# Three expert stages sorted by expert in 256-row blocks, with the experts held in SBUF

### What does this kernel compute?

```python
# layer 0: top 2 of 8 experts, each 128 -> 512 -> 128
xe = xe.at[idx1, pos1].add(xt * keep1[:, None])
xe = xe.at[idx2, pos2].add(xt * keep2[:, None])
h = jax.nn.gelu(jnp.einsum('ecd,edf->ecf', xe, W1) + b1[:, None, :], approximate=False)
ye = jnp.einsum('ecf,efd->ecd', h, W2) + b2[:, None, :]
out = ye[idx1, pos1] * (w1 * keep1)[:, None] + ye[idx2, pos2] * (w2 * keep2)[:, None]
...
# layer 1: top 1 of 8, and a dense branch rW1, rW2 for every token
moe_out = jnp.einsum('te,etd->td', oh, ye) * gate_val
rm = jax.nn.gelu(xt @ rW1 + rb1, approximate=False) @ rW2 + rb2
ff = moe_out * coef[:, 0:1] + rm * coef[:, 1:2]
...
x = x + 0.5 * _L0_ffn_ref(_layernorm(x, axis=-1), ...)   # stage ("moe", ALL): 16 tiles of 128 tokens
x = x + _L0_attn_ref(_layernorm(x, axis=-1), ...)
x = x + 0.5 * _L0_ffn_ref(_layernorm(x, axis=-1), ...)   # stage ("moe", OWN): the own batch, 8 tiles
x = x + 0.5 * _L1_ffn_ref(_layernorm(x, axis=-1), ...)   # stage ("l1", FULL): 8 tiles
```

### Which lines change?

Both expert stages of layer 0 use the sorted scheme too, with two rows for each token: 32 tiles of rows make 16 blocks of 256 and 23 pairs over all tokens, 16 tiles make 8 blocks and 15 pairs in the own batch. The eight experts of a layer (4 MB) lie in one SBUF tile, W_all, 32 KB on each partition, over memory that the attention stages use; the first two experts are loaded while attention still runs, the others after it. TensorE and VectorE read an expert at an offset that they load from a table into a register. The copy of the experts in DRAM and the ring are gone. Tokens land in four buffers instead of two and are turned two blocks ahead instead of one. Small work (capacity, coefficients, biases) moves beside the pairs. In layer 1 the second dense unit moves behind the pairs. Some clearing of buffers by GpSimd moves from the start of the kernel to the ends of the sorted stages.

```diff
@@ -115,12 +115,22 @@
         self.sub = width // P
         self.blocks = self.rows // self.sub
         self.pairs = self.blocks + EXPERTS - 1
         self.dense = len(quads(tiles)) if layer else 0
-        self.slot0 = 1 if layer else 0
+        self.head = 1 if layer else 0
+        nq = len(quads(tiles))
+        work = [("keep", 0), ("keep", 1)] if not layer else []
+        work += [("coefs", q) for q in range(nq)]
+        if layer:
+            work += [("b2", q) for q in range(nq)]
+        if tiles is ALL:
+            work += [("a1", 0), ("bias", 0)]
+        self.side = dict(enumerate(work, 1))
     def slot(self, p):
-        return (p + self.slot0) % W_RING
+        return (p + self.head) % 2
 def offsets(cols):
...
@@ -353,7 +363,15 @@
         a1_w = sb("a1_w", [P, 4, DIM])
+        resident_only = ExitStack()
+        W_all = resident_only.enter_context(nc.sbuf_tensor("W_all", [P, EXPERTS * 2 * FFN], F32))
+        resident_only.close()
...
-            def by_expert(st):
+            def load_experts(layer, first, stop):
+                w1, w2 = d[f"L{layer}_ffn_W1"], d[f"L{layer}_ffn_W2"]
+                for e in range(first, stop):
+                    at = e * 2 * FFN
+                    sp.dma_start(W_all[:, at:at + FFN], w1[e]).then_inc(expert_in[e], 16)
+                    sp.dma_start(W_all[:, at + FFN:at + 2 * FFN].rearrange("p (c o) -> p c o", c=FC),
+                                 w2[e].rearrange("(c p) o -> p c o", p=P)).then_inc(expert_in[e], 16)
...
-            experts(0, ALL, 0, 2)
-            for dst, src in LOADS[VECTORS:]:
-                sp.dma_start(dst, src).then_inc(loaded, 16)
+            load_experts(0, 0, EXPERTS)
             for kind, arg in PLAN:
-                if kind == "moe":
-                    if arg is OWN:
-                        sp.wait_ge(mem_taken, 3 * NT)
-                    experts(0, arg, 0 if arg is OWN else 2)
-                    n.xn += len(quads(ALL))
-                    if arg is ALL:
-                        build_experts()
-                    continue
-                stacks(arg)
-                n.xn += len(quads(arg.normed))
-                if arg is FULL:
-                    by_expert(BY_EXPERT)
-                elif kind == "l1":
-                    experts(1, arg.out_tiles)
+                if kind == "moe" and arg is ALL:
+                    by_expert(SORTED_ALL, len(quads(ALL)))
+                elif kind == "moe":
+                    sp.wait_ge(mem_taken, 3 * NT)
+                    load_experts(0, 0, 2)
+                    sp.wait_ge(o_free, n.o + 2)
+                    load_experts(0, 2, EXPERTS)
+                    by_expert(SORTED_OWN, len(quads(ALL)))
+                elif arg is FULL:
+                    sp.wait_ge(y_done, n.u + 2)
+                    load_experts(1, 0, 2)
+                    stacks(arg)
+                    n.xn += len(quads(arg.normed))
+                    load_residual()
+                    sp.wait_ge(o_free, n.o + 2)
+                    load_experts(1, 2, EXPERTS)
+                    by_expert(SORTED_FULL, len(quads(arg.out_tiles)))
+                else:
+                    stacks(arg)
...
+                n.token_quads += len(quads(st.tiles))
+                pool.wait_ge(tokens_stored, 16 * n.token_quads)
...
                 pool.wait_ge(ids_ready, n.pairs)
-                tokens(0)
-                weights(1)
-                tokens(1)
-                weights(2)
-                base = n.u + st.dense
-                if st.dense:
-                    pool.wait_ge(y_done, base + 2)
-                weights(3)
+                for b in range(LANDING):
+                    tokens(b)
+                base = n.u + st.head
                 for p in range(st.pairs):
-                    if p + 2 < st.blocks:
+                    if p + LANDING < st.blocks:
                         pool.wait_ge(x_split, n.xs + st.dense + p + 1)
-                        tokens(p + 2)
-                    if p + W_RING < st.pairs:
-                        pool.wait_ge(y_done, base + p + 3)
-                        weights(p + W_RING)
+                        tokens(p + LANDING)
                     b = p - (EXPERTS - 1)
                     if b >= 0:
                         pool.wait_ge(y_free, base + p + 3)
                         spread_rows(b)
-                n.u = base + st.pairs
+                n.u += st.dense + st.pairs
                 n.xs += st.dense + st.blocks
+                n.rows_in_sum += 16 * st.rows
+                if st.tiles is ALL:
+                    pool.wait_ge(row_out, n.rows_in_sum)
+                    clean_stacks()
+                clean_values()
             for kind, arg in PLAN:
                 if kind == "moe":
-                    n.xn += len(quads(ALL))
-                    n.u += len(quads(arg)) * EXPERTS
-                    n.xs += len(quads(arg))
+                    by_expert(SORTED_ALL if arg is ALL else SORTED_OWN, len(quads(ALL)))
...
-                first_up(tiles)
-                if st:
+                if st and layer:
+                    first_up(tiles, 0, 2)
                     places(st)
-                if not layer:
-                    pe.wait_ge(picks_ready, n.picks + 1)
-                    n.picks += 1
-                    for which, pick in enumerate((pick1b, pick2b)):
-                        bank = v_bank()
-                        pe.matmul(bank[:, 0:len(tiles) * EXPERTS], M("before"),
-                                  tiles_of(pick, tiles).rearrange("p t e -> p (t e)"),
-                                  start=True, stop=False, skip_group_check=True)
...
@@ -1291,59 +1328,91 @@
                     pe.wait_ge(gelu_done, FC * u + (c + 1))
                     for m, (wp, xp) in enumerate(((0, 0), (0, 1), (1, 0))):
-                        ins = pe.matmul(pU[c][:, 0:w], W1S[k][wp][:, c * P:(c + 1) * P], v["XS"][:, xp, bass.ds(at, w)],
+                        ins = pe.matmul(pU[c][:, 0:w], W1S[k][wp][:, c * P:(c + 1) * P], v["XS"][xp][:, bass.ds(at, w)],
                                         start=(m == 0), stop=(m == 2))
                     ins.then_inc(h_ready, 1)
             def pair_down(st, p, u):
-                k = st.slot(p)
-                n.ring[k] += 1
-                w2 = ring[k][:, FFN:2 * FFN].rearrange("p (c o) -> p c o", c=FC)
+                v = pair_views(st)
+                at = pe.value_load(v["expert_at"][0:1, p:p + 1], min_val=0, max_val=(EXPERTS - 1) * 2 * FFN)
                 pe.wait_ge(gelu_done, FC * u + 2 * FC)
-                pe.wait_ge(ring_in[k], 16 * n.ring[k])
+                if p < EXPERTS:
+                    pe.wait_ge(expert_in[p], 32 * n.resident)
                 pe.wait_ge(y_free, u + 1)
                 y = pO[u % 2]
                 for r in range(st.sub):
                     for c in range(FC):
-                        ins = pe.matmul(y[:, r * P:(r + 1) * P], hidden[u % 2][:, c, r * P:(r + 1) * P], w2[:, c, :],
+                        ins = pe.matmul(y[:, r * P:(r + 1) * P], hidden[u % 2][:, c, r * P:(r + 1) * P],
+                                        W_all[:, bass.ds(at + (FFN + c * P), P)], start=(c == 0), stop=(c == FC - 1))
...
+                        n.coef += 1
+                        pe.wait_ge(coef_ready, n.coef)
+                    turn_coefs(st.layer, quads(st.tiles)[x])
+                elif what == "b2":
+                    add_b2(st.layer, quads(st.tiles)[x])
+                elif what == "a1":
+                    pe.wait_ge(loaded, 16 * len(LOADS[VECTORS:]))
+                    turn_a1()
+                elif what == "bias":
+                    wide_bias()
             def by_expert(st):
+                n.resident += 1
                 pe.wait_ge(s_free, n.s + 2)
                 if st.dense:
-                    blocks = quads(st.tiles)
-                    width = len(blocks[0]) * P
                     n.w2[0] += 1
-                    for b in range(1, len(blocks)):
-                        pe.wait_ge(x_split, n.xs + b + 1)
-                        up(0, n.u + b, b, width)
-                        down(0, n.u + b - 1, width)
-                    row_ids(st)
-                    down(0, n.u + st.dense - 1, width)
-                    n.coef += 1
-                    pe.wait_ge(coef_ready, n.coef)
-                    for quad in blocks:
-                        turn_coefs(st.layer, quad)
-                    for quad in blocks:
+                    dense_down(n.u, BLK)
+                base = n.u + st.head
+                pe.wait_ge(table_ready, n.pairs)
+                for b in range(AHEAD):
+                    turn_tokens(st, b)
+                for p in range(st.pairs):
+                    pair_up(st, p, base + p)
+                    if p + AHEAD < st.blocks:
+                        turn_tokens(st, p + AHEAD)
+                    side_work(st, p)
+                    if p:
+                        pair_down(st, p - 1, base + p - 1)
```

(113 more changed lines are left out.)

403 lines of the change are left out of this document (227 added, 176 removed).

### What does the profiler show before the change?

One profiled execution on the slowest core, in us unless ns is written; L12 is line 12 of the kernel. 1 busy time (PEld: TensorE's weight loads), 2 busy tenths in 40 slices (PEclk: granted clock), 3 DMA queues, 4 the chain that ended last, 5 costly groups with the idle time before them and its releaser, 6 DMA issues.

```text
span 1291.8 us, 25957 instructions; the slowest of 8 cores (1280.2 to 1291.8 us)
## 1 busy us (share of the span) xinstructions
PE 1077.4 (83%) x10709; PEld 718.8 (56%) x10709; DVE 735.8 (57%) x1537; ACT 602.8 (47%) x841; POOL 190.9 (15%) x384
## 2 busy tenths in 40 slices
PE   4999999888798999997999559999877844963869
PEld 3899999743344445446899412222246842641448
DVE  5423222477877777756322588888536435644744
ACT  2443444355555555572444217777652321431663
POOL 4000000127661010030000300000003230201100
PEclk9999999887799999996999859999877877986879
DMA  6000006021111111000110021110002315203113
GB/s 144 25 17 18 25 9 135 6 38 26 21 24 27 29 20 23 15 27 17 31 44 18 11 37 18 18 23 2 18 18 78 103 50 139 68 3 92 39 50 103
DMA packets 50791, 51.84 MB, mean 40 GB/s; under 512 B 9361, under 2 KB 35058, under 8 KB 50674
## 3 DMA queue, kind: packets, MB, share of 16 engines
q1 hardware_dynamic: 46850, 40.02, 14.5%
q0 software_dynamic: 2096, 6.82, 1.7%
q10 hardware_dynamic: 1728, 3.34, 0.9%
HBM read 32.86 MB, written 10.68 MB: 34 GB/s over the span
## 4 chain that ended last, share of the span: by engine, by line
PE 61%; DVE 23%; ACT 4%; SPq 4%; issue 3%; DMA 3%; POOL 1%; DVEq 0%; ACTq 0%
PE pO L1389 15%; DVE negmax L2477 15%; PE banks L1376 12%; PE pO L1591 8%; PE banks L1556 4%; PE banks L1534 4%; PE pO L1605 2%; SPq L692 2%; PE banks L1514 2%; DMA QS<-max_rows 2%; PE pO L1179 2%; PE pO L1310 1%; DVE XN L2017 1%; PE banks L1294 1%; PE banks L1208 1%
## 5 line engine op out<-in xcount | busy, mean ns | idle before, releaser
L2477 DVE TENSOR_REDUCE negmax<-banks 128x2 f32<-128x1024 f32 (+4 forms) x384 | 396.8, 1065 | 119.3 <-PE banks L1534 65.0
L1815 ACT ACTIVATE hidden<-banks,bias 128x512 f32<-128x512 f32 (+1 forms) x236 | 147.6, 658 | 191.6 <-PE banks L1376 191.5
L1909 ACT ACTIVATE XN<-banks 128x1024 f32<-128x1024 f32 x160 | 163.6, 1027 | 93.4 <-PE banks L1514 56.3
L1389 PEld LDWEIGHTS pO<-WR,hidden 128*128 128x128 f32 x1744 | 204.3, 193 | 3.6
L1389 PE MATMUL pO<-WR,hidden 128*128 128x128 f32 x1744 | 205.3, 276 | 0.0
L2317 DVE SCALAR_TENSOR_TENSOR X<-pO,coef,X 128x128 f32<-128x128 f32 x218 | 61.8, 344 | 237.3 <-PE pO L1389 237.2
L1534 PE MATMUL banks<-KS,QS 48*128 48x512 bf16 x704 | 135.8, 396 | 54.1 <-DVE negmax L2477 25.6
L1376 PE MATMUL banks<-XS,W1S 128*128 128x512 f32 (+1 forms) x708 | 174.4, 398 | 2.7 <-ACT hidden L1815 1.8
L1556 PE MATMUL banks<-QS,KS 51*128 51x512 bf16 (+3 forms) x768 | 123.9, 354 | 31.4 <-DVE negmax L2477 23.5
L1376 PEld LDWEIGHTS banks<-XS,W1S 128*128 128x128 f32 x708 | 129.7, 200 | 27.4 <-issue 4.6
L1534 PEld LDWEIGHTS banks<-KS,QS 48*128 48x128 bf16 x704 | 33.8, 95 | 166.5 <-issue 104.7
(11 more groups left out here) (307 smaller groups left out, 1154.8 us busy)
## 6 DMA issues: line engine op xcount, KB each, us to landing
WR<-in_L_ffn_W_dram SPq DMA_DIRECT2D x48, 256.0 KB, 2.9
expert_dram<-in_L_ffn_W_dram SPq DMA_DIRECT2D x16, 256.0 KB, 8.8
k_stack_dram<-Kp ACTq DMA_DIRECT2D x12, 272.0 KB, 4.7
KS<-k_stack_dram SPq DMA_DIRECT2D x28, 102.0 KB
KS<-Kp SPq DMA_DIRECT2D x52, 51.0 KB
QS<-Qp SPq DMA_DIRECT2D x50, 48.0 KB
KS<-Kp SPq DMA_DIRECT2D x52, 34.0 KB
QS<-Qp SPq DMA_DIRECT2D x50, 32.0 KB
```

The costliest lines, as they stand in the source:

```text
L1389: ins = pe.matmul(y[:, r * P:(r + 1) * P], hidden[u % 2][:, c, r * P:(r + 1) * P], W2[k][:, c, :], start=(c == 0), stop=(c == FC - 1))
L1815: act.activation(hidden[u % 2][:, c, 0:w], pU[c][:, 0:w], ACT.Gelu, bias=bias1[k][:, c:c + 1]).then_inc(gelu_done, 1)
L1909: act.activation(PT[at % PT_RING], pair.rearrange("p h f -> p (h f)"), ACT.Exp, scale=SCALE).then_inc(exp_done, 1)
L2477: dve.tensor_reduce(dst, src, AX_X, ALU.max, negate=True).then_inc(a_free, 1)
```

### How long did it take before?

| what | value |
|---|---|
| median of 3 runs | 1300.52 us (1298.6 to 1325.83) |
| profiled execution, its own time | 1293.62 us |
| its span on the slowest core | 1291.8 us (cores: 1280.2 to 1291.8) |
| PE busy | 1077.4 us, 83% |
| DVE busy | 735.8 us, 57% |
| ACT busy | 602.8 us, 47% |
| POOL busy | 190.9 us, 15% |
| matmuls down (pO<-WR,hidden) | 1744, 205.3 us |
| matmuls up (banks<-XS,W1S) | 708, 174.4 us |
| DMA | 51.84 MB, mean 40 GB/s |

### Faster or slower?

Change in run time: -5.3%.

| | before | after |
|---|---|---|
| median of 4 runs, us | 1299.56 | 1227.85 |
| lowest to highest, us | 1295.79 to 1325.83 | 1227.09 to 1235.48 |
| time of the profiled run, us | 1293.62 | 1235.48 |
| its span on the slowest core, us | 1291.8 | 1233.7 |

The ratio is 0.9466, with a 95% interval of 0.9421 to 0.9511: the kernel is 5.3% faster. The forecast of 1185 us was too low by 43 us, and its range (1155 to 1222) does not hold the time.

A forecast was written before the change was run, and what follows sets the result against it. TensorE was taken to bound layer 0's unsorted expert stages. Gains and losses of 90 + 32 - 10 + 8 - 5 = 115 us gave 1185 us, range 1155 to 1222, with 0.96 for faster by over 2%.

The forecast's parts named there:

- first stage, gain: Layer 0's first expert stage: 133 us of TensorE work go, 43 come back in head, tail and adding back; net 90 us.
- second stage, gain: Layer 0's second expert stage: 58 us of TensorE work go, 26 come back in head and tail; net 32 us.
- That TensorE was the limit, and that sorting shortens its work: Unsorted stages of layer 0: TensorE busy throughout near clock 1.0; sorting takes off 133 and 58 us, all on the path.
- 23 x 3.22 = 74: First stage: 23 sorted pairs at the already sorted stage's steady 3.22 us replace 207 us of TensorE by 74.
- GpSimd's issues at 5 us: First stage: 64 indirect DMAs, one every 1.2 us, take 78 us and pace it as closely as TensorE; 5 us more.
- The head at 22 and 16 us: Places, row ids, first gathers, unhidden in layer 0: 22 us first stage, 16 second, slow first pairs included.
- The tails at 12 and 10 us more, and 9 for adding back: Last pair to next projection: 12 us more in the first stage, 10 in the second; adding back 9 in the first.
- 8 us in layer 1, as no pair waits for a ring slot: Third stage: eleven pairs take 44 us where 3.22 each would be 35; about 8 us come back without ring waits.
- 10 us for a lower clock: Layer 0's two sorted stages: TensorE's clock falls after the new waits, taking some 10 us off the gain.
- The rival that ended slower: Table work, register-addressed weights and GpSimd's issues make a pair some 7 us: 144 us more, 1330 us; chance of slower 0.01.

### Why was the prediction right on the direction and 43 us too low?

**The main cause of the gain** is the expert work that TensorE no longer does in the first stage: with that stage alone put back to every expert on every token, the kernel took 1278.1 us instead of 1227.85, so it carries 50 of the 72 us. The second stage brings about 6 (1234.2 us with it alone put back). Layer 1's stage, with its experts resident and its second dense unit behind the pairs, went from 94.6 to 81.3 and 82.5 us in the traces, some 12.

**The main cause of the shortfall** is that a sorted stage has a start, a middle and an end with limits of their own, and on die 1 also a cost of its indexed DMAs. The forecast sum was 115 us, the measured gain 72 (58 between the two profiled executions, from which the table is made). Terms in us, from the traces of one core of each die; the forecast gave a stage's gain net of head and tail, and 15 us off for clock and GpSimd over all:

| term | forecast | core 0 (die 0) | core 6 (the slowest, die 1) |
|---|---|---|---|
| head of the first stage, excess of its first two pairs included | 22 | 34.0 | 40.6 |
| the other 21 pairs of the first stage, at 3.22 each | 67.6 | 92.9 | 105.9 |
| first stage, gain | 90 | 61.6 | 40 |
| head of the second stage, likewise | 16 | 25.6 | 31.3 |
| second stage, gain | 32 | 14 | 5 |
| layer 1's stage, gain | 8 | 13 | 12 |

- **That TensorE was the limit, and that sorting shortens its work: right.** Its busy time fell from 1077.4 to 924.9 us.
- **"23 x 3.22 = 74" for the first stage (its 23 pairs of an expert and a block, in us): the step that missed most.** It gave all 23 pairs the price of a bare one. That price was right: in the last third of the stage core 0 has down projections at 144.53, 147.75 and 150.97 us, 3.22 apart, just as the stage that was sorted before. But the 21 pairs after the first two took 92.9 us on core 0 where 3.22 each make 67.6. Of these 25 us some 11 lie in the first eight of them, 12 in the four pairs at the first scatter (next point), and 2 in the last pair. The 207 us of TensorE from which 74 were taken held side work that stays. In the early pairs TensorE is busy for 31.8 of 32 us and a pair takes 4.6: 1.4 more than the bare 3.22, for the turning of tokens and the matmuls of coefficients and masks. That side work can be moved, but not dropped: with it begun seven pairs later, the early pairs took 3.4 to 3.8 us, the later ones 4.8 to 6.7, and the kernel 1226.3 us.
- **GpSimd's issues at 5 us: right that they bear on the pace, too small and wrong in how.** The forecast had only their number; their order counts as much. GpSimd stood idle for 14.2 us at the wait of the first scatter, with the next gather behind it. From there on, four pairs of the first stage took 9.6, 4.2, 7.8 and 3.5 us, 25.1 where 3.22 each make 12.9. With the scatters two pairs later they took 3.8 each, and die 0's median fell from 1207.7 to 1187.0 us. With the scatters' issues alone made cheap and their place kept, the pair at the first scatter stayed at 8.3 us. With gathers and scatters both cheap and the order kept, the four took 17.0 us. So the wait makes the gathers late, and the price of each issue decides how fast GpSimd catches up; on core 0 either one mended takes most of it away.
- **The head at 22 and 16 us: mis-sized, 34 and 26 on die 0.** It was scaled down from a stage whose head lay partly under dense units, but the chain of table steps grows with the rows. It takes 21 us from the logits to the row ids: VectorE is busy for 17.5, one step over 4096 columns 4.43 of it, and beside it GpSimd takes 9 us for its part of the table, which is ready last. Another 9 us pass to the first pair: the first tokens land and are turned after 5, and VectorE is free to split them after 8. The first two pairs take 10.2 us instead of 6.4.
- **The tails at 12 and 10 us more, and 9 for adding back: the sum right in the first stage, 4 us short in the second, and partly by luck.** From the end of the last expert matmul to the next projection the first stage's tail went from 9.0 to 31.1 us, 22 more where 12 + 9 = 21 were forecast, and the second's from 7.2 to 21.4, 14 more where 10 were. The forecast took 12 and 10 from the difference of two readings, 22.7 us in layer 1 and 12.6 in the first stage, which don't start at the same point. 12.6 us before the next projection the last 32 matmuls down begin; they end 9.0 before it. The 22.7 start where the chain leaves TensorE, at 1039.88, while layer 1's pairs went on to 1044.15, 18.4 before it. Both ends, from the timeline of the kernel before:

```profile
238.68 7.31 PE L1389 MATMUL pO<-WR,hidden 128*128 128x128 f32 x64
...
254.95 2.05 PE L1451 MATMUL banks<-XT,a_qk 128*128 128x512 f32 x2 [0.78 <-issue]
```

```profile
1042.20 1.95 PE L1310 MATMUL pO<-PT_more,hidden 128*128 128x128 f32 x16
...
1062.54 1.19 PE L1451 MATMUL banks<-XT,a_w 128*128 128x512 f32 x1 [0.78 <-issue]
```

- **8 us in layer 1, as no pair waits for a ring slot: the size near, the reason wrong.** Its eleven pairs went from 48.3 us to 45.2 on core 0 and 46.5 on core 6, 2 to 3 us. The other 10 lie ahead of them: from the gate to the first pair it took 27.9 us before and 17.5 after, with one dense unit there instead of two, while the tail, which now holds the other, stayed at 18.4 to 18.6.
- **10 us for a lower clock: right in kind, not sized by a run.** After a wait of 3.58 us the sixteen matmuls of a down projection took 3.78 us instead of 1.95, which is the step between the two levels of the clock, 1.2 and 2.4 GHz, and the window with these waits had a granted clock of 0.83, the tail 0.60. The Trainium skill says in "TensorE: Matmul & The Clock Gate", section "What's actually happening", that the throttled clock is the default state and that activity releases it; by that rule the trace agrees, 3.78 against 1.95 us.
- **Left out altogether: the dies.** With indexed DMAs in both stages of layer 0, cores of die 1 show stretches of 3 to 8 us in which ScalarE, VectorE and GpSimd all stand with their inputs ready. Their first two pairs took 15.8 to 18.7 us in place of die 0's 10.2 to 12.6, and die 1 ended 16 us after die 0. With the same bytes moved by plain DMAs to rows in order, the kernel took 1203.8 us, 24 less (32 by the ratios), the dies ended at 1192.9 and 1189.3, and no such stretch was left in either stage. Not all of the 24 us belongs to the stretches, since die 0, which shows none, ended 15 us earlier too, and die 1 34. What sets the dies apart is 6 to 16 us in five runs of the kernel after, against -4 to 8 in three with plain DMAs. The forecast, made from a kernel with indexed DMAs in one late stage, had no term for it. The Trainium skill says in "DMA: Bandwidth & Descriptors", section "SWDGE vs HWDGE vs iDMA", that DMAs issued from GpSimd, direct and indirect alike, have their descriptors computed by software on it. The trace has 0.56 us for a plain issue against 0.95 to 1.0 for an indexed one. This difference is the same on both dies, and they gained 15 and 34 us, so more than the issue time is at work on die 1.
- **The rival that ended slower** (a pair of 7 us through weights addressed by a register, table work and issues) fell: sixteen down matmuls took 1.95 us and the pair 3.22 us, with offsets read from a table as without.

**Open.** What holds die 1's engines is not known. The profile names only "remote". Of the DMA landings on record on a core, die 1 has 7200 to 7360 and die 0 8363 to 8374 for the same program, where before die 1 had 6722 to 6726 and die 0 6550 to 6590; so the recording itself suffers there, and part of the stretches in a profiled run may be its doing. Plain DMAs took the kernel to 1203.8 us (1198.4 to 1205.4 in three runs), but they changed the issue time and the addresses as well, and spans and clocks of the cores were recorded in every run, so no run tells a real cost from one of the recording. How far better ordered scatters shorten the kernel, not die 0 alone, rests on one run of 1220.1 us. And no run changed the head: that its strands on VectorE and GpSimd are level is read from the trace alone.

### What carries over to other kernels?

When a dense stage is replaced by a sorted one, subtract only the matmuls that go, keep the side work that was counted in the busy time, and read the new head as a serial chain over all its engines, with every step scaled to the new number of rows; here the head and the first two slow pairs took back 34 of 133 us in the first stage and 26 of 58 in the second, on the better die. In an in-order queue that issues both loads and stores, look at what stands behind each wait: one store whose data is late held back a load whose buffer was long free. And judge such a change by the slowest core and by die, since an edit that gave one die 21 us moved the kernel by about 8.

### What was unexpected of the hardware?

- Indexed DMAs in two stages of all eight cores set the dies apart: medians 1207.7 and 1223.6 us in the profiled run and 6 to 16 us apart in five, against 1192.9 and 1189.3, and -4 to 8 us in three, with plain DMAs of the same bytes. Before the change, with indexed DMAs in layer 1 only, all cores of the profiled run lay within 12 us.
- An indexed DMA of 128 rows (64 KB) keeps GpSimd for 0.95 to 1.0 us and 0.3 more before the next; a plain one for 0.56.
- GpSimd took 7.09 us for an elementwise operation on 128x1024 bf16 that began together with a VectorE operation of 4.43 us, and then 1.91 us for another of that size alone. In the second stage it was 3.06 us on 128x256 beside a VectorE operation of 2.29, and in layer 1 0.45 us on 128x64 with none beside it. Less VectorE's time, 2.7 and 0.8 us are left for four times and one times the size, as if GpSimd's operation hardly moved on while VectorE's ran. No run tests this.
- Reading the weights' offset from a table costs TensorE nothing that shows: a pair stayed at 3.22 us.
